# Products of split fp32r parts replaced by plain fp32 products in a fused attention and feed-forward kernel

### What is the reference?

```python
# first attention, one head of 128, full 1024 x 1024 scores per sequence
h = layernorm(x)
q, k, v = h @ Wq.T + bq, h @ Wk.T + bk, h @ Wv.T + bv
q, k = q * t + rotate_every_two(q) * t, k * t + rotate_every_two(k) * t
x = x + softmax(q @ k.T / 8) @ v

y = layernorm(x)
for l in range(2):                        # then x + the result of these two layers
    h = shift_token(y)                    # half of the channels from the token before
    q, k, v = split(h @ wqkv[l], 3)       # 128 -> 3 x 512, 8 heads of 64
    q, k = l2norm(q) * qs, l2norm(k) * ks # then rotary position tables
    o = local_attention(q, k, v)          # windows of 64 and the window before
    y = y + o @ wo[l]
    h = layernorm(shift_token(y)) * lg + lb
    a, g = split(h @ w1[l] + b1[l], 2)    # 128 -> 2 x 341
    y = y + (a * gelu(g)) @ w2[l] + b2[l]
```

### What does the change do?

Every product of `split3` becomes one plain fp32 matmul of the unrounded operands, and the copies and subtractions that made the parts go. The waits on the low parts become waits on the full operands. The weights and the keys and queries of the first attention get fp32 tiles of their own; the order of the engines' other work and the PSUM banks stay.

```diff
-        wqkv_h = sb("wqkv_h", [P, DEPTH, 3 * INNER], F32R)
-        wqkv_l = sb("wqkv_l", [P, DEPTH, 3 * INNER], F32R)
+        wqkv = sb("wqkv", [P, DEPTH, 3 * INNER])
-        w1_h = sb("w1_h", [P, DEPTH, 2, HE], F32R)
-        w1_l = sb("w1_l", [P, DEPTH, 2, HE], F32R)
+        w1g = sb("w1g", [P, DEPTH, 2, HE])
...
-        def split3(eng, o, hi, lo, wh, wl, start=True, stop=True):
-
-            eng.matmul(o, hi, wh, start=start, stop=False)
-            eng.matmul(o, hi, wl, start=False, stop=False)
-            return eng.matmul(o, lo, wh, start=False, stop=stop)
...
-            for l in range(DEPTH):
-                gp.wait_ge(s_wh, l + 1)
-                for n in range(3):
-                    weights_low(l, n)
-            gp.wait_ge(s_wh, DEPTH + 1)
-            up_low(0, 0)
-            up_low(0, 1)
-            low(3, kTl[:, group(2)], kT32[:, 0, :], kTh[:, group(2)], s_kh, s_kl[2])
-            up_low(1, 0)
-            up_low(1, 1)
             gp.wait_ge(s_bpe, 1)
-            gp.wait_ge(s_wl, 10)
-            gp.memset(v_own[:, :, :, DH:DH + 1], 1.0).then_inc(s_ready, 1)
+            gp.wait_ge(s_wg, DEPTH)
+            gp.memset(v_own[:, :, :, :], 1.0).then_inc(s_ready, 1)
...
-            def run_hTl(g):
-                s = g % R
-                need(dve, a_hTh, g + 1)
-                dve.tensor_tensor(hTl[:, s, :], ps[:, bank("hT", g), 0:P], hTh[:, s, :].bitcast(F32), ALU.subtract).then_inc(d_hTl, 1)
...
-            def run_hnTl(g):
-                s = g % R
-                need(dve, a_hnTh, g + 1)
-                dve.tensor_tensor(hnTl[:, s, :], ps[:, bank("hnT", g), 0:P], hnTh[:, s, :].bitcast(F32), ALU.subtract).then_inc(d_hnTl, 1)
...
             def run_S(g):
                 b = bank("S", g)
-                need(pe, s_ql[g // GT], 1)
+                need(pe, s_aq, g // GT + 1)
                 for n in range(2):
                     half = 2 * (g // TB) + n
-                    need(pe, s_kl[half], 1)
-                    last = split3(pe, ps[:, b + n, :], qh[:, g * P:(g + 1) * P], ql[:, g * P:(g + 1) * P],
-                                  kTh[:, group(half)], kTl[:, group(half)])
+                    need(pe, s_ak, half + 1)
+                    last = pe.matmul(ps[:, b + n, :], qT32[:, g * P:(g + 1) * P], kT32[:, group(half)], start=True, stop=True)
                 last.then_inc(s_asc, 1)
...
-                hi, lo = (t[:, s:s + 2, :].rearrange("p r n -> p (r n)") for t in (hnTh, hnTl))
+                h = hnT[:, s:s + 2, :].rearrange("p r n -> p (r n)")
                 for a in range(2):
-                    last = split3(pe, ps[0:HK, bank, a * 2 * P:(a + 1) * 2 * P], w1_h[:, l, a, cols], w1_l[:, l, a, cols], hi, lo)
+                    last = pe.matmul(ps[0:HK, bank, a * 2 * P:(a + 1) * 2 * P], w1g[:, l, a, cols], h, start=True, stop=True)
                 return last
...
             def run_q(g):
                 s = g % R
-                need(pe, s_wl, 10)
-                need(pe, d_hTl, g + 1)
-                split3(pe, ps[:, bank("q", g), :], hTh[:, s, :], hTl[:, s, :],
-                       wqkv_h[:, g // T, 0:INNER], wqkv_l[:, g // T, 0:INNER]).then_inc(p_q, 1)
+                need(pe, s_wqkv, 16)
+                need(pe, a_hTc, g + 1)
+                pe.matmul(ps[:, bank("q", g), :], hT[:, s, :], wqkv[:, g // T, 0:INNER], start=True, stop=True).then_inc(p_q, 1)
```

More of the change, by code:

```diff
@@ L20 @@
 F32 = mybir.dt.float32
-F32R = mybir.dt.float32r
 BF16 = mybir.dt.bfloat16
@@ L56 @@
 AT = dict(w2=10, q=1, k=1, qT=2, oT=4, v=1, up2=8, pT0=3, up0=8, kT=2, wo=4, up1=8, pT1=3, hnT=6, sc=2, hT=0, pv0=3,
[L57 to L60, removed]
+          pv1=3, hnTc=6, vc=1, hTc=0, ex0=2, ex1=2, oTc=3, sqq=0, sqk=0, gl0=7, gl2=7, kTc=1, pTc0=2, gl1=7, pTc1=2,
+          mx0=2, rc0=3, nb0=2, mx1=2, rc1=3, on0=3, nb1=2, on1=3, xo=9, pq=0, pk=0, qTc=1, hn=5, bn=4, n2=0, u0=7,
+          ag=4, u2=7, x2=3, nfl=0, ep=4, sd=0, sd2=4, u1=7, qa=0, ka=0, nw=0, km=0, fx=4, Dh=0, Dvb=3, Dh2=5, Dout=12)
 PE_ORDER = ("w2", "q", "k", "qT", "oT", "v", "up2", "pT0", "up0", "kT", "wo", "up1", "pT1", "hnT", "sc", "hT", "pv0",
@@ L186, in build @@
         newt = sb("newt", [P, TB])
[L187 to L190, removed]
+        kT32 = sb("kT32", [P, T * P])
+        qT32 = sb("qT32", [P, T * P])
+        hT = sb("hT", [P, R, P])
+        hnT = sb("hnT", [P, R, P])
         nmax = sb("nmax", [P, 2])
@@ L219, in build @@
         xnT = spot(2052, [P, 2, GT * P])
-        kT32 = spot(3076, [P, 2, GT * P])
         mid = spot(16256, [P, MID])
@@ L227, in build @@
         w1 = spot(4100, [P, DEPTH, 2, HE])
-        w1g = spot(5468, [P, DEPTH, 2, HE])
-        wqkv = spot(10016, [P, DEPTH, 3 * INNER])
-        qT32 = spot(13184, [P, 2, GT * P])
         va = spot(17116, [P, T, D])
@@ L234, in build @@
         xn = [pa[:, n, 0:GT * D] for n in range(2)] + [va[:, TB + n * GT:TB + (n + 1) * GT, :].rearrange("p a n -> p (a n)") for n in range(2)]
-        hTh, hTl = (t[:, 0:R * P].rearrange("p (r n) -> p r n", r=R) for t in (qh, ql))
-        hnTh, hnTl = (kTh[:, n * R * P:(n + 1) * R * P].rearrange("p (r n) -> p r n", r=R) for n in range(2))
         h_r = spot(0, [P, R, D])
@@ L267, in build @@
         s_waT = sem("s_waT")
-        s_wh = sem("s_wh")
-        s_wl = sem("s_wl")
         s_wg = sem("s_wg")
@@ L283, in build @@
         s_ak, s_aq, s_av = (sem(f"s_a{n}") for n in "kqv")
-        s_kh, s_qh = sem("s_kh"), sem("s_qh")
-        s_kl, s_ql = ([sem(f"s_{n}l{g}") for g in range(NG)] for n in "kq")
         s_asc = sem("s_asc")
@@ L303, in build @@
         p_pv0, p_pv1, p_oT, p_wo, p_hnT, p_up0, p_up1, p_up2, p_w2 = (sem(f"p_{n}") for n in "pv0 pv1 oT wo hnT up0 up1 up2 w2".split())
-        a_hTh, a_sqk, a_sqq, a_kTc, a_vc, a_ex0, a_ex1, a_pTc0, a_pTc1 = (sem(f"a_{n}") for n in "hTh sqk sqq kTc vc ex0 ex1 pTc0 pTc1".split())
-        a_oTc, a_hnTh, a_gl0, a_gl1, a_gl2 = (sem(f"a_{n}") for n in "oTc hnTh gl0 gl1 gl2".split())
-        d_x, d_hTl, d_pk, d_pq, d_n2, d_nfl, d_sd, d_qTc, d_mx0 = (sem(f"d_{n}") for n in "x hTl pk pq n2 nfl sd qTc mx0".split())
+        a_hTc, a_sqk, a_sqq, a_kTc, a_vc, a_ex0, a_ex1, a_pTc0, a_pTc1 = (sem(f"a_{n}") for n in "hTc sqk sqq kTc vc ex0 ex1 pTc0 pTc1".split())
+        a_oTc, a_hnTc, a_gl0, a_gl1, a_gl2 = (sem(f"a_{n}") for n in "oTc hnTc gl0 gl1 gl2".split())
+        d_x, d_pk, d_pq, d_n2, d_nfl, d_sd, d_qTc, d_mx0 = (sem(f"d_{n}") for n in "x pk pq n2 nfl sd qTc mx0".split())
         d_mx1, d_nb0, d_nb1, d_rc0, d_rc1, d_on0, d_on1, d_x2, d_bn = (sem(f"d_{n}") for n in "mx1 nb0 nb1 rc0 rc1 on0 on1 x2 bn".split())
-        d_ag, d_ep, d_sd2, d_hn, d_hnTl, d_u0, d_u1, d_u2, d_xo = (sem(f"d_{n}") for n in "ag ep sd2 hn hnTl u0 u1 u2 xo".split())
+        d_ag, d_ep, d_sd2, d_hn, d_u0, d_u1, d_u2, d_xo = (sem(f"d_{n}") for n in "ag ep sd2 hn u0 u1 u2 xo".split())
         g_qa, g_ka, g_km, g_fx = (sem(f"g_{n}") for n in "qa ka km fx".split())
@@ L420, in run_Dvb @@
                 s = g % R
-                need(sp, s_ready, 2)
                 need(sp, a_vc, g + 1)
@@ L506, in _ @@
             gp.memset(x2s[:, 0, :], 0.0).then_inc(s_zero, 1)
-            def low(n, o, full, high, ready, done):
-                need(gp, ready, n)
-                gp.tensor_tensor(o, full, high.bitcast(F32), ALU.subtract).then_inc(done, 1)
             def table(a, l):
@@ L526, in second_rstd @@
                 newton(gp, rstd1[:, rows], var1[:, rows], newt1[:, :], s_newt1, n)
[L528 to L535, removed]
             def run_qa(g):
@@ L585, in step @@
                     run_fx(g)
-            low(1, kTl[:, group(0)], kT32[:, 0, :], kTh[:, group(0)], s_kh, s_kl[0])
             gp.wait_ge(s_seed0, 2)
             newton(gp, rstd[:, TB:T], var[:, TB:T], newt[:, :], s_newt0, 0)
-            gp.wait_ge(s_kl[1], 1)
-            low(2, ql[:, group(1)], qT32[:, 1, :], qh[:, group(1)], s_qh, s_ql[1])
             gp.wait_ge(s_mid, 16)
@@ L616, in _ @@
             table(0, 0)
-            low(4, kTl[:, group(3)], kT32[:, 1, :], kTh[:, group(3)], s_kh, s_kl[3])
             table(1, 0)
-            low(3, ql[:, group(2)], qT32[:, 0, :], qh[:, group(2)], s_qh, s_ql[2])
             second_rstd(0)
-            low(4, ql[:, group(3)], qT32[:, 1, :], qh[:, group(3)], s_qh, s_ql[3])
             second_rstd(1)
@@ L688, in transposed @@
                 act.activation(xnT[:, n % 2, :], ps[:, bank, :], ACT.Copy).then_inc(s_axTs, 1)
-            def high(n, full, o, ready, done):
-                need(act, ready, n + 1)
-                act.activation(o[:, group(n)], full[:, n % 2, :], ACT.Copy).then_inc(done, 1)
             transposed(0, 2)
             transposed(1, 3)
-            high(0, kT32, kTh, s_ak, s_kh)
-            high(0, qT32, qh, s_aq, s_qh)
-            high(1, kT32, kTh, s_ak, s_kh)
             def run_Tc(g):
@@ L721, in astep @@
                     run_ex(j - 1)
[L722 to L733, removed]
             def exponentials(g, s, b):
```

(174 more changed lines are left out.)

### What does the profiler show before the change?

The page is one execution under the profiler, slowest core; times in us unless marked ns, Lnnn a source line. Parts: engine busy times, 40 slices in busy tenths (PEclk is TensorE's granted clock), DMA queues, the critical chain, the costliest instruction groups (busy, mean ns, idle before and its releaser), DMA issues.

```text
span 427.1 us, 12664 instructions
## 1 busy us (share of the span) xinstructions
PE 407.8 (95%) x4489; PEld 356.3 (83%) x4489; DVE 373.2 (87%) x1066; ACT 324.3 (76%) x693; POOL 254.1 (60%) x619
## 2 busy tenths in 40 slices
PE   3989999999999996999999999999999999999997
PEld 2678898878887875889898898989898988988987
DVE  5595668999999996799989899999999999999686
ACT  1267454647857878589898989898898989897962
POOL 0258842667857765356666666556676767766440
PEclk9989999999999999799999999999999999999999
DMA  8800001021014011111111211111111122211201
GB/s 265 336 3 0 2 4 24 2 53 23 5 42 90 13 35 38 31 40 41 44 41 41 63 40 39 40 42 42 40 42 43 39 46 55 63 39 41 52 14 44
DMA packets 29846, 20.88 MB, mean 49 GB/s; under 512 B 20326, under 2 KB 24550, under 8 KB 29528
## 3 DMA queue, kind: packets, MB, share of 16 engines
q1 hardware_dynamic: 29640, 20.01, 18.5%
q10 hardware_dynamic: 144, 0.07, 0.1%
HBM read 6.43 MB, written 1.05 MB: 18 GB/s over the span
## 4 chain that ended last, share of the span: by engine, by line
PE 82%; DVE 11%; issue 3%; ACT 3%; DMA 1%; DVEq 0%; ACTq 0%
PE ps L325 8%; PE ps L327 8%; PE ps L326 8%; PE ps L1910 7%; PE ps L1994 6%; PE ps L1899 6%; PE ps L1928 6%; PE ps L1844 5%; PE ps L1956 3%; PE ps L2006 3%; PE ps L1949 3%; PE ps L1974 3%; PE ps L1986 3%; PE ps L1837 3%; PE ps L1893 2%
## 5 line engine op out<-in xcount | busy, mean ns | idle before, releaser
L739 ACT ACTIVATE arena<-ps,arena,yy 128x128 f32<-128x128 f32 x256 | 93.3, 468 | 15.7 <-DVE arena L1207 15.3
L345 POOL TENSOR_TENSOR newt_n<-yy 128x17 f32<-128x17 f32 (+2 forms) x102 | 21.9, 215 | 67.9 <-DVE yy L1041 62.5
L540 POOL TENSOR_TENSOR arena<-arena 128x512 f32<-128x512 f32 x32 | 41.1, 1286 | 13.0 <-DVE arena L1192 12.9
L1189 DVE TENSOR_TENSOR arena<-ps,xtab 128x512 f32<-128x512 f32 x64 | 43.8, 684 | 4.8 <-PE ps L327 3.3
L1202 DVE TENSOR_REDUCE arena<-ps 128x4 f32<-128x512 f32 x64 | 43.6, 684 | 4.7 <-PE ps L1899 4.6
L325 PE MATMUL ps<-wqkv_h,qh 128*128 128x512 f32 x96 | 44.5, 464 | 1.2 <-DVE ql L1225 0.7
L545 POOL TENSOR_TENSOR arena<-arena 128x512 f32<-128x512 f32 x32 | 40.9, 1278 | 6.6 <-DVE arena L1192 6.5
L1192 DVE TENSOR_TENSOR arena<-ps,xtab 128x512 f32<-128x512 f32 x64 | 43.5, 680 | 0.0
L1322 DVE TENSOR_REDUCE mm<-arena 128x16 f32<-128x1024 f32 x32 | 38.4, 1200 | 0.4 <-ACT arena L803 0.4
L327 PE MATMUL ps<-wqkv_h,ql 128*128 128x512 f32 x96 | 38.2, 398 | 0.0
L326 PE MATMUL ps<-wqkv_l,qh 128*128 128x512 f32 x96 | 38.1, 397 | 0.0
(11 more groups left out here) (152 smaller groups left out, 1185.6 us busy)
## 6 DMA issues: line engine op xcount, KB each, us to landing
arena<-arena SPq DMA_DIRECT2D x64, 130.0 KB, 2.3
arena<-in_wqkv SPq DMA_DIRECT2D x1, 1536.0 KB, 12.4
arena<-in_xpos SPq DMA_DIRECT2D x1, 1024.0 KB, 9.4
arena<-xs SPq DMA_DIRECT2D x32, 32.0 KB
out<-x_in SPq DMA_DIRECT2D x16, 64.0 KB, 1.6
arena<-xs SPq DMA_DIRECT2D x32, 31.8 KB
arena<-x2s SPq DMA_DIRECT2D x30, 32.0 KB
arena<-x2s SPq DMA_DIRECT2D x30, 31.8 KB
```

Source lines behind the costliest of these rows:

```text
L739: last = act.activation(pr[:, s % 2, b, c, :], ps[:, bank("sc", g)[b], c * P:(c + 1) * P], ACT.Exp, bias=nb[:, s, b * HP + c:b * HP + c + ...
L1189: dve.tensor_tensor(qk[:, r, a, :].rearrange("p (h c) -> p h c", h=H), ps[:, b, :].rearrange("p (h c) -> p h c", h=H), xtab[:, 2 * a, row: ...
```

### How long did it take before?

| | us |
|---|---|
| median of 3 runs | 429.08 (427.65 to 431.69) |
| the profiled execution | 428.9 |
| its span in the trace | 427.1 |

### Faster or slower?

The edit cost 5.1% of the run time.

| | before | after |
|---|---|---|
| median, us | 430.38 (427.65 to 432.47, 4 runs) | 450.73 (448.68 to 452.55, 4 runs) |
| span of the profiled execution, us | 427.1 | 446.8 |
| PE busy, us | 407.8 | 431.0 |
| DVE / ACT / POOL busy, us | 373.2 / 324.3 / 254.1 | 362.5 / 321.5 / 238.1 |
| matmul instructions | 4489 | 4265 |

The changed kernel takes 1.0514 times the time of the one before (95% interval 1.0472 to 1.0557). It has 224 matmul instructions fewer and 23.2 us more of TensorE time.

A forecast was written before the change was run, and what follows sets the result against it. The prediction took TensorE to bound the kernel: 28 us of added matmul time, less 1 to 2 us hidden and 1 to 2 us of shortened chains, left about 25 us. It forecast 454 us, between 446 and 461 us.

The forecast's parts named there:

- One product is two records: TensorE: an fp32 product is recorded as two matmuls, 0.86 us for 512 columns, against 0.69 us for three fp32r products.
- The body: From 178 to 400 us TensorE is busy 221.98 of 222 us, so its own added time counts almost at full price.
- The whole sum: Added TensorE time: 16.3 us for q, k, v, 5.4 first attention's scores, 6.7 up projection, together 28; about 25 stays.
- The mis-sized term: Between 68 and 105 us TensorE has 1.2 us idle and VectorE is nearly as full; 1 to 2 us hides there.
- The shortened chains: Before the first scores and each last up projection, removed rounding and subtracting shortens a chain by some 1 to 2 us.
- The way to the other side: Two recorded fp32 matmuls overlap: product 0.43 us, TensorE loses some 45 us, end near 405 us; faster by over 1%: 0.04.

The follow-up runs named there:

- the first two experiments: Kernel before with split3's three fp32r products made one fp32 product, parts still made: 449.94 us; changed kernel with three fp32r products per fp32 product: 427.01 us.

### Why was the prediction right, and which term was mis-sized?

**The main cause.** A plain fp32 product costs TensorE more time than three fp32r products of the same size, and TensorE was the engine that set the pace. A product of 512 columns takes 0.86 us instead of 3 x 0.23 = 0.69 us, an up projection 0.86 us instead of 6 x 0.12 = 0.72 us. With only TensorE's products exchanged, and every split, copy and wait left as it was, the kernel took 449.94 us against 450.73 us for the whole change and about 430 us before. With everything exchanged except the number and kind of TensorE's products it took 427.01 us, 0.9937 times before. The loss follows TensorE's products; the removed work on the other engines gave back about 1 us of it.

**One product is two records.** The prediction read from the trace that eight fp32 projections issued by the program are 16 recorded matmuls, and took 0.86 us for a product. That was the step on which the direction hung, and it held to the hundredth beside the new operands. The diff suggests the opposite, three instructions becoming one, and so does the table of lines: it gives a mean of 398 ns for an fp32r matmul and about 600 ns for an fp32 matmul of 512 columns, both of which count a matmul's own pipelined time and neither of which is the pace. The page "FP8 and Floating Point Precision" of the Trainium skill, section "TensorE Precision Notes", says that true fp32 makes four passes through the array. In the trace here the 0.86 us are 3.7 times the 0.23 us of an fp32r product, and the kernel before had three of those in place of each.

**The body.** The prediction said that TensorE's cost counts in full where TensorE is full. Tiles are counted here from 0 to 31 by the transpose of their input on TensorE; tile 10 to tile 31 is the body, 182.04 to 385.54 us before. The changed products there are worth 14.9 us by the chain, and the stretch grew from 203.50 to 218.82 us, by 15.32 us. VectorE's busy time in 198 us of it fell from 188.18 to 172.89 us. With the parts still made it was 181.30 us, and the body took the same 218.82 us: the removed work bought nothing there.

**The whole sum** was 28 us of added matmul time, of which 25 us were to stay. The kernel before to the kernel after grew by 19.7 us in the profiled executions and by 20.4 us in the medians. The prediction of 454 us was 3 us too high, and the measured time lies in its range. The forecast growth was further off, by 4.6 us; the base helped, since the median of before was 429.08 us in three runs and 430.38 us in four. Part of the gap is clock and not mechanism. At like clock the growth was 21.1 us (at 0.992: 449.71 us against 428.83 and 428.33 us) to 22.6 us (452.55 and 451.75 us at 0.989 against 429.38 to 429.61 us at 0.988), and in the profiled executions 2.8 us of the difference to 22.5 us are clock (last section). So 2 to 4 us of the forecast 25 us are missing by mechanism.

**The mis-sized term** is what hides between tile 0 and tile 9, from 67.59 to 163.01 us before. The prediction took off 1 to 2 us, and 4.8 us hid there: 7.1 us of added products, 2.28 us of growth. Before tile 0 another 0.4 us hid (3.4 us of products, 3.00 us of growth), and at the end 1.0 us. The prediction took TensorE's idle time, 1.2 us from 68 to 105 us, for the slack. But in this stretch TensorE did not set the pace all the time. The chain that ended last went through it for only 47.3 us of the 95.4 us before, and through VectorE for 34.9 us; after the change it went through TensorE for 94.5 of 97.7 us. TensorE's records cover the short gaps, because each counts from its own start to its modelled end, 0.1 to 0.2 us beyond the next start. Priced by the chain, TensorE's instructions from tile 0 to tile 9 before add up to some 88 us (an estimate from the spacing of each kind of matmul), so about 7 us were slack, of which the idle column showed 2.4. This slack was there before and did not come from the removed work: with the parts still made, the same stretch grew by 2.88 us, and its chain went through TensorE for 91.2 us.

**The shortened chains.** 1 to 2 us were taken off for the copies and subtractions ahead of the first scores and of the last up projections. The size was near, the place was not. Against the kernel that still makes the parts, the changed kernel was 0.5 us faster at a clock of 0.996 and 1.3 us at 0.992, and 0.6 us of that sit between tile 0 and tile 9. Ahead of tile 0 nothing can be seen. From the first transposes of the first attention to tile 0 the kernel before took 43.58 us, at a granted clock of 0.96 from 24 to 68 us; with the parts gone and TensorE's work as before it took 41.89 us, at 1.00. Four per cent of 44 us is 1.8 us (an estimate), so the clock accounts for that difference. The kernel after had 0.96 there too and took 46.18 us: 2.60 us more than before, for 3.4 us of added products.

**The way to the other side** was that an fp32 product costs 0.43 us after all, with an end near 405 us. The 0.86 us refute its condition. Its price was also too good: with two of the three fp32r products left out, some 82 us less of matmul time where that case had 45, the kernel still took 414.20 us (one run), since VectorE was then busy 194.46 of 198 us of the body.

**What stays open.** That VectorE's work holds the stretch from tile 0 to tile 9 before the change is read from the chain; no run made VectorE's work there shorter or longer by itself. Of the 1.0 us that hid at the end no cause is shown.

### What carries over to other kernels?

Price a matmul by the distance between starts in a full stretch, and count how many records one product of the program makes: three fp32r products beat one fp32 product here by 0.17 us for 512 columns. On an engine that is full, this price is the whole story, and work taken from engines that are right behind it buys nothing until the full engine is relieved. A busy share near 97% made of pipelined matmuls hid about 7% of slack here; look which engine the chain goes through in each stretch, and sum the work by the chain's spacings, before you call a stretch full.

### What else the runs showed of the hardware

The granted clock fell between tile 9 and tile 10, ahead of the first product with `w2`, in some executions and not in others, and that is why this stretch got shorter, from 19.03 to 16.93 us. In the profiled executions of the kernels before and after, and of the first two experiments, TensorE sat idle for over 3 us there. Before (busy us of PE, PEld, DVE, ACT and POOL with their instructions, granted clock, DMA share, GB/s):

```profile
160.00:170.00 10.00, 6.17 (x95) 5.01 (x94) 7.13 (x25) 8.78 (x21) 6.22 (x16) 0.95 0.18 39
170.00:180.00 10.00, 10.00 (x56) 9.15 (x56) 6.68 (x13) 4.32 (x8) 2.56 (x2) 0.71 0.14 32
```

and after:

```profile
160.00:170.00 10.00, 9.66 (x90) 7.24 (x94) 9.29 (x30) 8.93 (x21) 5.47 (x15) 1.00 0.03 7
170.00:180.00 10.00, 6.69 (x74) 4.72 (x67) 6.10 (x16) 6.00 (x15) 5.73 (x15) 1.00 0.31 68
```

TensorE's wait was of the same size in both:

```profile
169.73 1.62 PE L1928 MATMUL ps<-w,arena 114*128 114x128 f32 x6 [3.38 <-ACT arena L739]
```

```profile
174.81 0.91 PE L1801 MATMUL ps<-w,arena 114*128 114x128 f32 x6 [3.31 <-ACT arena L668]
```

The six matmuls behind it took 1.62 us before and 0.91 us after: the first ran at the level of 1.2 GHz (0.50 of full speed from 170 to 175 us), the second at 2.4 GHz. The length of the wait does not tell the two apart: with three fp32r products for each on the changed waits it was 3.31 us and the clock fell, and with TensorE's products alone exchanged it was 3.53 us and the clock stayed at 1.00. The lower level cost the profiled execution of before about 2.8 us: the kernel with TensorE's products alone exchanged took 17.13 us there, 1.90 us less, where its products should have added 0.9 us. Where the clock fell with the changed waits and the old amount of TensorE work, the stretch took 18.83 us. Runs of one kernel differ by this: the kernel before took 425.95 us at a mean granted clock of 1.000 and 431.99 us at 0.980. What decides whether the clock falls after such a wait stays open here.
